# Six windowed-attention and feed-forward layers: single-head attention tiles in shared PSUM banks, with softmax sums from a column of ones

### What is the reference?

```python
def attn_layer(x, Wqkv, qs, ksc, Wo):            # 16 heads of 64, windows of 32 tokens
    q, k, v = split(x @ Wqkv)                    # heads
    q = l2norm(q) * qs;  k = l2norm(k) * ksc
    q = rotary(q) * scale;  k = rotary(k) / scale
    sim = einsum('bhwie,bhwje->bhwij', q, own_and_previous_window(k)) * 8
    attn = softmax(where(mask, -max, sim), -1)
    return einsum('bhwij,bhwje->bhwie', attn, own_and_previous_window(v)) @ Wo

def ffn_layer(x, g, bln, W1, b1, W2, b2):
    xn = (x - mu) / sqrt(var + 1e-5) * g + bln
    a, gate = split(xn @ W1 + b1)
    return a * gelu(gate) @ W2 + b2

for i in range(6):
    x = attn_layer(shift_tokens(x), ...) + x
    x = ffn_layer(shift_tokens(x), ...) + x
```

### Which lines change?

Keys and values are stored without zero blocks (`kT`, `v2`). A score or mix call is now 32 matmuls, one for each head and window: 64 rows, 32 output rows, 64 columns (65 for the mix). The two heads of a pair write two different banks. Scores and mixes share these two banks; their column ranges overlap by four columns, and a mask or a mix waits until the last reader of the other is done. The values carry a 65th column of ones, so column 65 of a mix is the sum of the softmax numerators; `denominators` is gone. The keys leave PSUM in one copy instead of two. The product of the norm's centred input with `ln_g` goes from VectorE to ScalarE. The memsets of the zero blocks go, and the lists of all engines have a new order.

```diff
-        k2 = sb("k2", [P, 2, 2, 2, TILES * PAIRS * 2, WINDOW])
+        kT = sb("kT", [P, 2, 2, TILES * PAIRS * 2, WINDOW])
-        v2 = sb("v2", [P, WINDOWS, 2, 2, HALF // 2])
+        v2 = sb("v2", [P, WINDOWS, 2, PAIRS * SUMMED])          # SUMMED = DIM_HEAD + 1
-        score_bank, mix_bank, ffn_bank, stat_bank = (bank(n) for n in ("score", "mix", "ffn", "stats"))
+        attn_banks = ctx.enter_context(nc.psum_tensor("attn", [P, 2, 512], F32))
+        ffn_bank, stat_bank = bank("ffn"), bank("stats")
+        SCORES, MIXES = slice(0, HALF // 2), slice(HALF - PAIRS * SUMMED, HALF)
...
             def key_out(u, h):
-                    for par in range(2):
-                        rows = slice(par * DIM_HEAD, (par + 1) * DIM_HEAD)
-                        nc.scalar.activation(
-                            by_window(k2[rows, h, par])[:, t * 2 * PAIRS:(t + 1) * 2 * PAIRS],
-                            turn_bank[0][rows, :].rearrange("p (n o k) -> p n o k", o=2, k=WINDOW),
-                            COPY).then_inc(k2_ready[h], 1)
+                    nc.scalar.activation(by_window(kT[:, h])[:, t * 2 * PAIRS:(t + 1) * 2 * PAIRS],
+                                         turn_bank[0][:, :].rearrange("p (n o k) -> p n o k", o=2, k=WINDOW),
+                                         COPY).then_inc(kT_ready[h], 1)
...
+            def scale_channels(u):                    # ScalarE; the VectorE one is removed
+                    nc.scalar.activation(xg[:, :], stat_bank[:, STAT], COPY, scale=vec("ln_g", layer(u))).then_inc(xg_ready, 1)
...
-            def denominators(u, h):
-                    nc.vector.tensor_reduce(den[:, h], heads(probs[:, h]), AX.X, ALU.add).then_inc(den_done[h], 1)
             def reciprocals(u, h):
-                    dve.wait_ge(den_done[h], u + 1)
-                    nc.vector.reciprocal(rden[:, h], den[:, h]).then_inc(rden_ready[h], 1)
+                    dve.wait_ge(mixed[h], u + 1)
+                    nc.vector.reciprocal(rden[:, h].rearrange("q (e p o) -> q e p o", e=2, o=1),
+                                         mixed_heads(DIM_HEAD, SUMMED)).then_inc(rden_ready[h], 1)
...
+            def attended(u, h, i):
+                    pe.wait_ge((shifted, normed)[i - PROBS][h], u + 1)
             def mask(u, h, after):
-                    nc.tensor.matmul(score_bank[:, :], ident16[:, :], windows16[:, u % TILES].rearrange("p h j -> p (h j)"),
-                                     start=True, stop=False, skip_group_check=True)
+                    attended(*after)
+                    for e in range(2):
+                        nc.tensor.matmul(attn_banks[:, e, SCORES], ident16[:, :],
+                                         windows16[:, u % TILES].rearrange("p h j -> p (h j)"),
+                                         start=True, stop=False, skip_group_check=True)
             def score(u, h):
                 for p in range(PAIRS):
-                    for w in range(TWIN):
-                        rows = slice(w * WINDOW, (w + 1) * WINDOW)
-                        last = nc.tensor.matmul(score_bank[rows, p * P:(p + 1) * P], qT[:, h, p, rows],
-                                                window_keys(t, w, h, p),
-                                                start=False, stop=True, skip_group_check=True)
+                    for e in range(2):
+                        for w in range(TWIN):
+                            rows = slice(w * WINDOW, (w + 1) * WINDOW)
+                            last = nc.tensor.matmul(attn_banks[rows, e, p * DIM_HEAD:(p + 1) * DIM_HEAD],
+                                                    qT[head_rows(e), h, p, rows], window_keys(t, w, h, p)[head_rows(e)],
+                                                    start=False, stop=True, skip_group_check=True)
...
             def mix(u, h, after):
+                attended(*after)
                 for p in range(PAIRS):
-                    for w in range(TWIN):
-                        last = nc.tensor.matmul(mix_bank[rows, p * P:(p + 1) * P], pT[:, h, p, rows],
-                                                v2[:, t * TWIN + w, :, h, p * DIM_HEAD:(p + 1) * DIM_HEAD],
-                                                start=True, stop=True, skip_group_check=True)
+                    at = MIXES.start + p * SUMMED
+                    for e in range(2):
+                        for w in range(TWIN):
+                            last = nc.tensor.matmul(attn_banks[rows, e, at:at + SUMMED], pT[head_rows(e), h, p, rows],
+                                                    v2[head_rows(e), t * TWIN + w, h, p * SUMMED:(p + 1) * SUMMED],
+                                                    start=True, stop=True, skip_group_check=True)
```

More of the change, by code:

```diff
@@ L35 @@
 NORM_FLOOR = 1e-24
+SUMMED = DIM_HEAD + 1
 K, Q, V = 0, 1, 2
@@ L121, in layers_kernel @@
         windows = sb("windows", [P, TILES, 2 * WINDOW])
-        windows16 = sb("windows16", [P, TILES, CHEADS, 2 * WINDOW], BF16)
+        windows16 = sb("windows16", [P, TILES, PAIRS, 2 * WINDOW], BF16)
         blocks = sb("blocks", [P, P])
@@ L198, in layers_kernel @@
             "loaded_x loaded_centring loaded_ident loaded_windows loaded_vectors loaded_rotary loaded_scales loaded_first")
-        mean_set, zeroed, v2_zeroed, v2_rest_zeroed, copied16 = sems(
-            "mean_set zeroed v2_zeroed v2_rest_zeroed copied16")
-        k2_zeroed, = pairs("k2_zeroed")
+        mean_set, zeroed, v2_zeroed, ones_set, copied16 = sems("mean_set zeroed v2_zeroed ones_set copied16")
         loaded_wqkv0 = sems("loaded_wk0 loaded_wq0 loaded_wv0")
@@ L223, in layers_kernel @@
         v_crossed, = sems("v_crossed")
-        k_turned, q_turned, k2_ready, qT_ready = pairs("k_turned q_turned k2_ready qT_ready")
+        k_turned, q_turned, kT_ready, qT_ready = pairs("k_turned q_turned kT_ready qT_ready")
         scored, peak_done, shifted, probs_ready = pairs("scored peak_done shifted probs_ready")
-        den_done, rden_ready, p_turned, pT_ready, mixed, normed = pairs(
-            "den_done rden_ready p_turned pT_ready mixed normed")
+        rden_ready, p_turned, pT_ready, mixed, normed = pairs(
+            "rden_ready p_turned pT_ready mixed normed")
         o_turned, oT_ready, wo_done = pairs("o_turned oT_ready wo_done")
@@ L265, in window_keys, with head_rows, of_bank, bank_order @@
             even, odd = sorted((at(own), at(other)))
-            return k2[:, h].rearrange("p e o n k -> p e (o n) k")[:, :, even:odd + 1:odd - even]
+            return kT[:, h].rearrange("p o n k -> p (o n) k")[:, even:odd + 1:odd - even]
+        def head_rows(e):
+            return slice(e * DIM_HEAD, (e + 1) * DIM_HEAD)
+        def of_bank(ap):
+            return ap.rearrange("q e (p d) -> q e p d", d=DIM_HEAD)
+        def bank_order(ap):
+            return ap.rearrange("q (p e d) -> q e p d", e=2, d=DIM_HEAD)
         def by_tile(ap):
@@ L330, in move @@
                 for par in range(2):
[L331 to L334, removed]
+                    to = par * DIM_HEAD + w % 2 * WINDOW
+                    values = vn[w * WINDOW:(w + 1) * WINDOW, t, par:par + 1].rearrange("k o h p c -> k o (h p c)")
+                    sp.dma_start(v2[to:to + WINDOW, first:first + n].rearrange("k s h c -> k s (h c)"),
+                                 values.broadcast_to([WINDOW, n, 2 * PAIRS * SUMMED])).then_inc(done, 16)
             sp.dma_start(acc[:, :], x_d).then_inc(loaded_x, 16)
@@ L352, in _ @@
                     at_least(sp, mixed[h], u - TILES + 1)
-                sp.wait_ge(v2_zeroed, 1 + V2_ACT)
-                if u > 0:
-                    sp.wait_ge(v2_rest_zeroed, WINDOWS - V2_POOL - V2_ACT)
+                if u == 0:
+                    sp.wait_ge(v2_zeroed, 1)
+                    sp.wait_ge(ones_set, 1)
                 for w in range(TWIN):
@@ L446, in inverse_root @@
                     nc.gpsimd.tensor_tensor(rstd[:, :], veps[:, :], minus_half[:, 0:1], ALU.pow).then_inc(rstd_ready, 1)
-            nc.gpsimd.memset(v2[:, 0:V2_POOL], 0.0).then_inc(v2_zeroed, 1)
-            nc.gpsimd.memset(k2[:, 1], 0.0).then_inc(k2_zeroed[1], 1)
-            pool.wait_ge(zeroed, 5)
+            nc.gpsimd.memset(v2[:, 0], 0.0).then_inc(v2_zeroed, 1)
+            nc.gpsimd.memset(vn[:, :, :, :, :, DIM_HEAD:SUMMED].rearrange("k t e h p o -> k (t e h) p o"), 1.0).then_inc(ones_set, 1)
+            pool.wait_ge(zeroed, 4)
             for t in range(TILES):
@@ L461, in _ @@
             for s in range(UNITS + 2):
-                layer_tables(s - 2)
-                rotate_queries(s - 1, 0)
                 add_queries(s - 1, 0)
+                add_keys(s - 1, 0)
+                rotate_queries(s - 1, 1)
                 norm_keys(s - 1, 0)
-                rotate_queries(s - 1, 1)
                 norm_queries(s - 1, 0)
+                add_keys(s - 1, 1)
                 inverse_root(s - 2)
                 add_queries(s - 1, 1)
+                norm_keys(s - 1, 1)
```

(133 more changed lines are left out.)

99 lines of the change are left out of this document (12 added, 87 removed).

### Where does the old version spend its time?

The page is one execution under the profiler, slowest core; times in us unless marked ns, Lnnn a source line. Parts: engine busy times, 40 slices in busy tenths (PEclk is TensorE's granted clock), DMA queues, the critical chain, the costliest instruction groups (busy, mean ns, idle before and its releaser), DMA issues. The chain is left out here.

```text
span 283.5 us, 7475 instructions; the slowest of 8 cores (280.9 to 283.5 us)
## 1 busy us (share of the span) xinstructions
PE 245.3 (87%) x2575; PEld 172.7 (61%) x2598; DVE 216.6 (76%) x562; ACT 194.5 (69%) x355; POOL 163.8 (58%) x182
## 2 busy tenths in 40 slices
PE   3669896999899899899899899899999989997664
PEld 2235563757767666676667567566566567666453
DVE  3478893698798797897897897897897886888513
ACT  4046858759758858768769768769678678588333
POOL 8367464467467558558558468467467466475000
PEclk9968998999999999999999999999999999999995
DMA  5961570691600793501892402853305505105000
GB/s 134 233 185 36 128 224 0 149 295 61 142 12 2 167 255 101 136 2 36 205 246 65 109 0 60 251 197 78 74 2 118 165 3 120 30 3 138 6 0 9
DMA packets 14293, 29.62 MB, mean 104 GB/s; under 512 B 2864, under 2 KB 5040, under 8 KB 14256
## 3 DMA queue, kind: packets, MB, share of 16 engines
q1 hardware_dynamic: 13392, 28.65, 39.1%
q10 hardware_dynamic: 864, 0.49, 0.6%
HBM read 17.20 MB, written 0.13 MB: 61 GB/s over the span
## 5 line engine op out<-in xcount | busy, mean ns | idle before, releaser
L933 PE MATMUL proj<-wqkv,x_attn 128*128 128x512 f32 x144 | 80.7, 645 | 8.9 <-ACT sq L486 4.3
L410 POOL TENSOR_TENSOR rcos<-rcos,rsin 128x512 f32<-128x512 f32 x24 | 30.4, 1269 | 34.3 <-DVE rcos L689 34.3
L486 ACT ACTIVATE sq<-proj 128x512 f32<-128x512 f32 x48 | 28.6, 597 | 29.1 <-PE proj L933 13.8
L916 PE MATMUL turn<-ident,qkr 128*128 128x128 f32 x192 | 30.2, 280 | 9.0 <-POOL qkr L417 6.7
L433 POOL TENSOR_TENSOR rcos<-rcos,rsin 128x512 f32<-128x512 f32 x24 | 30.5, 1270 | 10.9 <-DVE rcos L689 10.9
L426 POOL TENSOR_TENSOR rsin<-q_raw,tables 128x512 f32<-128x512 f32 x24 | 30.5, 1270 | 9.5 <-ACT q_raw L493 9.5
L417 POOL TENSOR_TENSOR qkr<-rcos,rnorm 128x512 f32<-128x512 f32 x24 | 25.0, 1042 | 17.9 <-issue 15.8
L675 DVE TENSOR_REDUCE ssum<-sq 128x16 f32<-128x1024 f32 x24 | 29.3, 1220 | 4.9 <-ACT sq L486 4.6
L689 DVE TENSOR_TENSOR rcos<-proj,tables 128x512 f32<-128x512 f32 x48 | 32.7, 681 | 0.4 <-ACT q_raw L493 0.4
L933 PEld LDWEIGHTS proj<-wqkv,x_attn 128*128 128x128 f32 x144 | 22.5, 197 | 16.8 <-issue 15.1
L516 ACT ACTIVATE k<-turn 64x512 f32<-64x512 f32 x48 | 28.3, 590 | 5.8 <-PE turn L916 5.2
(11 more groups left out here) (111 smaller groups left out, 444.1 us busy)
## 6 DMA issues: line engine op xcount, KB each, us to landing
v<-vn SPq DMA_DIRECT2D x72, 128.0 KB, 2.4
wqkv<-in_Wqkv_dram SPq DMA_DIRECT2D x11, 768.0 KB, 9.0
wo<-in_Wo_dram SPq DMA_DIRECT2D x6, 512.0 KB, 4.2
v<-vn SPq DMA_DIRECT2D x36, 64.0 KB, 2.0
w<-in_W_dram SPq DMA_DIRECT2D x6, 342.0 KB, 5.2
w<-in_W_dram SPq DMA_DIRECT2D x6, 192.0 KB, 6.7
wqkv<-in_Wqkv_dram SPq DMA_DIRECT2D x3, 256.0 KB, 9.0
rotary<-in_rotary_dram ACTq DMA_DIRECT2D x1, 256.0 KB, 4.3
```

What stands on the lines that cost most here:

```text
L410: nc.gpsimd.tensor_tensor(rcos[:, h, K], rcos[:, h, K], rsin[:, h, K], ALU.add).then_inc(k_added[h], 1)
L486: nc.scalar.activation(sq[:, h, i], proj_bank[i][:, :], ACT.Square).then_inc(squared[i][h], 1)
L916: return nc.tensor.transpose(out, in_, ident[:, :])
L933: nc.tensor.matmul(proj_bank[h if i == V else i][:, :], x_attn[:, tokens(u)], wqkv[:, layer(u) % 2, h, i], start=True, stop=True).then_inc ...
```

### How fast was the old version?

| | before |
|---|---|
| median of 3 runs | 286.57 us (285.64 to 287.72) |
| the profiled execution's own time | 285.39 us |
| its span, slowest core | 283.5 us (cores 280.9 to 283.5) |
| PE busy (matmul) | 245.3 us, 87% |
| DVE busy | 216.6 us, 76% |
| ACT busy | 194.5 us, 69% |
| POOL busy | 163.8 us, 58% |

### What did the forecast say?

The prediction took TensorE to set the pace. From 286.6 us it took 6 us for shorter waits and 9 us for cheaper score and mix calls, giving 272 us, range 258 to 298.

### What happened to the run time?

The edit cost 3.8% of the run time.

The changed kernel takes 297.79 us (median of 4 runs, 296.0 to 298.09) against 286.57 us before: ratio 1.038, 95% interval 1.032 to 1.044, so slower by some 11 us.

The account below looks back on a forecast made before the run.

Parts of the forecast that it names:

- TensorE sets the pace: Whole kernel: TensorE's list repeats every 20.54 us, 87% busy, so work taken from other engines hardly counts by itself.
- A score or mix call was put at 0.9 us for 1.08: Each of 48 score or mix calls: 64 passes and weight loads at 10 ns each, 0.9 us for 1.08.
- the 26 ns from pass to pass: Score and mix calls before: 32 passes in 1.08 us, read as four column tiles running at once.
- The rival, a call bound by its weight loads at 1.94 us: Score and mix calls: 26 ns is a load-matmul pair's pace; 1.94 us a call, 322 us in all; slower 0.28.
- The sum behind it: Score and mix passes: near 1 ns a projection column, so a quarter of 128 columns is about 27 ns.
- The 10 ns from pass to pass: New score and mix calls: pace taken as 10 ns, since instructions may not come at the possible 7 ns.
- which saves about 9 us: The 48 score and mix calls: 0.9 us a call shortens the whole kernel by about 9 us.
- covered by a turn and a projection: Shared score and mix banks: they add waits, but the new order puts a turn and a projection between; no size.
- the new order, 0.5 us a step, through shorter waits: All engines' lists: lighter VectorE and ScalarE and the new order shorten TensorE's waits, 6 us over 12 units.
- instructions may not come that fast: Within a score or mix call: a reservation against the 7 ns pace and 0.7 us call; 10 ns taken instead.

### Why was the prediction wrong?

The main causes of the measured 11 us are two, of about the same size. First, the new order of VectorE's list put the rotary products of half 1's keys behind half 0's inverse norm, and TensorE waited 1.22 us for a bank in most steps (0.37 before): with these two products alone moved forward the kernel took 291.47 us, 6 us less than the changed kernel. About 1.0 of the 1.22 us goes with one small VectorE operation of that norm, which took 1.18 us beside a GpSimd product where it takes 0.18 alone; with the products moved forward it was never stretched, and no run parts the stretch from the order. Second, TensorE ran out of instructions: it has 60% more of them, and blocks of 16 KB waited behind weight transfers, so that a core stood 2.5 to 7.5 us (before: nothing over 0.5 us). With the weights of layers 1 to 5 left out of the transfers the changed kernel took 291.94 us, by the ratios to the kernel before (1.038 and 1.021) 5 us less; the kernel before, treated alike, took 286.14 us, the same as ever. No run takes both away, and the stops cover part of the waits for squares, so it is not shown that the two add up to the whole.

The prediction was 272 us (258 to 298), with 0.63 on faster. Step by step:

- "TensorE sets the pace": true of the kernel before (19.2 us busy in a step of 20.5), and it stayed true only in so far as the others waited for it. Its own busy time fell, from 245.3 to 240.1 us on the slowest core, and its waits grew by more (behind 20 us, mean of the 8 cores, from 19.8 to 37.3 us).
- A score or mix call was put at 0.9 us for 1.08, on the reading that the 26 ns from pass to pass in the kernel before were columns of one row tile and that the two row halves would overlap in part. It measured 0.86 us. The rival, a call bound by its weight loads at 1.94 us, did not occur. This mechanism was right and the size close. The sum behind it has a slip: a quarter of 128 columns at 1 ns is 32 ns, and the 27 ns come out only with the second pass of a projection counted alone (1.02 less 0.59 us for 512 columns, 0.84 ns a column). The 10 ns from pass to pass were a guess that met the measured figure. The Trainium skill, TensorEngine Tiling (Array Packing), § Key Properties, says that different tiles can load weights and multiply in parallel; the trace agrees, with 64 passes of 224 ns each and their 64 loads in 0.86 us.
- "which saves about 9 us": the first step that failed. A cheaper call was taken as a shorter kernel. With the new tiles alone, in the old order, the kernel took 295.57 us; even its cores' spans less the stops for instructions (279.2 to 282.9 us) lie just 1 to 2 us under those of before (280.9 to 283.5). What was saved came back as waits for the shared banks and their inputs, which the prediction named and took as covered by a turn and a projection: behind 20 us, mean of the 8 cores, TensorE's waits for the subtraction of the peaks and for the turned probabilities went from 2.0 us to 10.4 in that run and to 12.1 in the changed kernel. The 48 cheaper calls save 10.6 us.
- "the new order, 0.5 us a step, through shorter waits": the second step that failed, and by sign. From 100 to 184 us TensorE waited 3.6 us for squares (before 1.5) and, ahead of the mixes, 3.1 us for the subtraction of the peaks (before 0), against 2.7 us saved at the turns of the keys. The new lists were in the diff; following VectorE's list between the projection of half 1's keys (at hand at 129.70 us in one step of the kernel after) and their square (done at 133.26) would have shown that the inverse norm stood in between, though not that one of its operations would be stretched. With the subtraction of the peaks moved forward the kernel took 295.44 us, 2 us less: the first mix then waited for the turned copy in its place (0.6 us a step for 0.9).
- What no step held: the length of the instruction stream. The prediction counted 64 passes and 64 loads for a call and said that "instructions may not come that fast", but only within a call. The page before shows the queue of instruction blocks, 21 blocks; 3,072 more instructions are 12 blocks more, and they travel on the DMA engines, which weight transfers kept 92% busy or more for 5 us around the first stop. The Trainium skill, Runtime: NRT & Kernel Launch, § Instruction fetch mechanics, says that instructions come in blocks of 16 KiB, 256 at a time, that the next is fetched by DMA while the current one runs, and that crossing a block is mostly hidden. On the size the trace agrees (33 blocks, 0.54 MB); that it is hidden held before and did not hold after.

Left open: with both VectorE moves together the kernel took 289.34 us, and a step without a stop 20.0 to 20.4 us. The cheaper calls show in TensorE's busy time there (18.8 us of a step of 20.4), but it stood for 1.55 us, most of it ahead of mixes and masks; whether an order of the lists exists that hides these waits was not tried. The `ln_g` product on ScalarE was not tried alone.

### What carries over to other kernels?

Splitting matmuls into more and smaller tiles pays in TensorE time only if its instruction stream is still fed: count the added instructions in blocks of 256 and look whether bursts of them fall together with large weight transfers; stops marked "issue" that come at the same instruction count on all cores, at different times, are the sign. Before an operation is moved to end a wait, look at what else the waiting matmul needs: here the subtraction of the peaks came earlier, the turned copy was then the last to come, and the kernel gained 2 us. When an engine is lightened, follow the chain of each step through the other engines' lists before counting the gain.

### What did the runs show of the hardware?

- 64 float32 passes of 64 rows by 32 columns, 64 columns long, with 64 weight loads take 0.86 us: about 10 ns from pass to pass ((0.86 less 0.22 for one pass) / 63), where 32 passes of 128 rows and 128 columns came every 26 ns.
- A block of instructions (16 KB) can come late behind data. With weights in flight TensorE of the changed kernel stopped behind exactly 671 matmuls and loads, on seven cores of eight, for 1.7 to 5.0 us at 38 to 43 us; with the weights of layers 1 to 5 left out of the transfers the same block came 1.4 to 5.1 us earlier on these cores, with 527 to 533 run, and no core stopped there.
- A stop of instructions costs more than itself. The granted clock of core 0 over 36 to 51 us, with the stop of 4.98 us in it, was 0.77; core 5, without the stop, kept 1.00. The projection behind the stop took 2.01 us for its two passes instead of 1.02. The two windows (last three numbers: clock, DMA share, GB/s):

```profile
36.00:51.00 15.00, 10.02 (x104) 6.89 (x103) 7.52 (x21) 5.78 (x11) 4.73 (x5) 0.77 0.34 105
```

```profile
36.00:51.00 15.00, 13.27 (x141) 9.54 (x140) 11.17 (x36) 10.59 (x20) 9.38 (x11) 1.00 0.60 158
```

- A small VectorE operation with two SBUF inputs stretched to the end of a GpSimd operation that ran beside it. In the kernel after (minimum, median, maximum in ns; in the kernel before the maximum of the same operation was 177):

```profile
L670 DVE SCALAR_TENSOR_TENSOR rnorm<-root_p,root x24: 174/176/1187, 19.4 to 266.3; 128x16 f32<-128x16 f32 x24
```

  On core 0 it began once at 130.16 us and ended at 131.34, the GpSimd product (begun at 130.04) at 131.31. On the eight cores it is stretched 73 times, and each time it ends 0.03 to 0.04 us behind the GpSimd product in which it began. The Trainium skill, SBUF — State Buffer, § Who interferes with whom, says that the port pair which the two engines share is an exclusive lock, that a VectorE instruction with two SBUF inputs contends there with a GpSimd instruction that reads SBUF, and that the order of issue decides which of them blocks. The trace agrees: the one that began second was the long one.
